# A two-layer convolution and selective-scan kernel: C multiplied four states at a time, the earlier sum added by TensorE, sampling weights in PSUM, and another order of loads

**Profiler page.** How to read it: one execution, slowest core, us unless ns; L and a number is a source line. 1 busy time by engine, 2 the same in 40 slices (tenths; PEclk the granted TensorE clock), 3 DMA queues, 4 the chain that set the end, 5 groups by cost and what they waited for, 6 DMA issues and landing times. The chain is left out here.

```text
span 38204.0 us, 599791 instructions
## 1 busy us (share of the span) xinstructions
PE 26852.8 (70%) x136872; PEld 17958.9 (47%) x136872; DVE 34045.3 (89%) x32935; ACT 26033.4 (68%) x62708; POOL 29493.2 (77%) x17524
## 2 busy tenths in 40 slices
PE   4477777677767777677767777667777677766666
PEld 3345554455535555354543555445554455534443
DVE  2279997999979999699997999889997999979999
ACT  0058885688848888488874888668885688845554
POOL 6659995799939999299983999659994799936665
PEclk7689988898888988889888898888888898887777
DMA  3346664566645666466654666556664566644444
GB/s 108 93 147 193 197 198 149 179 195 197 198 136 190 196 196 199 134 191 196 197 188 143 192 197 198 173 157 193 196 198 143 185 195 196 198 129 154 159 161 155
DMA packets 3067301, 6684.44 MB, mean 175 GB/s; under 512 B 645626, under 2 KB 1424348, under 8 KB 3058532
## 3 DMA queue, kind: packets, MB, share of 16 engines
q1 hardware_dynamic: 2624228, 5467.96, 44.1%
q0 software_dynamic: 442368, 1208.55, 11.3%
HBM read 6049.07 MB, written 625.80 MB: 175 GB/s over the span
## 5 line engine op out<-in xcount | busy, mean ns | idle before, releaser
L1391 POOL TENSOR_TENSOR f_hc<-f_hs,f_hc 128x1024 f32<-128x1024 f32 x8192 | 19702.5, 2405 | 1893.6 <-DVE f_hs L1317 1777.0
L1317 DVE TENSOR_TENSOR_SCAN f_hs<-f_da,f_hs,f_pb 128x512 f32<-128x512 f32 x15872 | 19693.8, 1262 | 0.0
L1219 ACT ACTIVATE f_da<-f_dt,aneg 128x512 f32<-128x512 f32 x16384 | 10923.6, 714 | 5082.8 <-DVE f_hs L1317 5048.1
L1078 PE MATMUL f_pb<-f_parts,sel 96*128 96x512 bf16 x16384 | 6719.7, 426 | 8125.2 <-DVE f_hs L1317 7982.5
L1334 DVE TENSOR_TENSOR f_pb<-f_pb,f_dtu 128x1024 f32<-128x1024 f32 x8192 | 9869.2, 1205 | 428.3 <-PE f_pb L1078 427.5
L1379 POOL DMA_INDIRECT f_g<-table,f_now x8064 | 8439.9, 1047 | 2281.8 <-issue 1186.2
L1089 PE MATMUL f_py<-ident,f_hc 128*128 128x128 f32 x65536 | 9904.3, 301 | 239.1 <-DVE f_ybuf L1324 205.3
L1089 PEld LDWEIGHTS f_py<-ident,f_hc 128*128 128x128 f32 x65536 | 8832.8, 157 | 1313.7 <-issue 654.5
L1238 ACT ACTIVATE f_g<-f_g,f_wrow 128x64 f32<-128x64 f32 x32256 | 8384.2, 334 | 0.0
L1078 PEld LDWEIGHTS f_pb<-f_parts,sel 96*128 96x128 bf16 x16384 | 1616.1, 101 | 12145.3 <-DVE f_hs L1317 11739.0
L1115 PE MATMUL f_pcv<-f_smp,f_wc 128*64 128x128 f32 x16128 | 3059.7, 341 | 29.6 <-ACT f_smp L1246 29.1
(11 more groups left out here) (193 smaller groups left out, 20268.7 us busy)
## 6 DMA issues: line engine op xcount, KB each, us to landing
f_hc<-crows SPq DMA_DIRECT2D x8192, 512.0 KB, 3.9
ysum<-f_ybuf SPq DMA_DIRECT2D x1024, 256.0 KB, 4.1
f_ybuf<-ysum SPq DMA_DIRECT2D x768, 256.0 KB, 4.2
f_g<-table,f_now POOLq DMA_INDIRECT x8064
table<-a_rows SPq DMA_DIRECT2D x32, 2112.0 KB, 15.5
gatebuf<-e_gate SPq DMA_DIRECT2D x256, 256.0 KB, 2.1
h_sm<-ysum SPq DMA_DIRECT2D x224, 256.0 KB, 3.0
h_gate<-gatebuf SPq DMA_DIRECT2D x224, 256.0 KB, 2.9
```

What stands on the lines that cost most here:

```text
L1078: last = pe.matmul(pb[:, 2 * (p % 2) + j, :], sel[:, n:n + 1].to_broadcast([96, P]), parts[:, x.slot, :], start=True, stop=True)
L1219: act.activation(da[:, n % 4, :], dt[:, x.slot, :], ACT.Exp, scale=keep["aneg"][:, x.k * DST + n:x.k * DST + n + 1])\
L1317: dve.tensor_tensor_scan(turn(hs[:, n, :], x), turn(da[:, at, :], x), turn(pb[:, at, :], x), 0.0 if begins else hs[:, n, last_col:last_col ...
L1391: pool.tensor_tensor(hc[:, p, :], hs[:, 2 * p:2 * p + 2, :].rearrange("p a b -> p (a b)"), hc[:, p, :], ALU.mult).then_inc(s["hc_ready"], 1)
```

**Starting point.**

| what | before |
|---|---|
| median of 3 runs (lowest to highest) | 38213.5 us (38212.32 to 38214.61) |
| profiled execution, its span | 38205.82 us, 38204.0 us |
| busy: PE, DVE, ACT, POOL (GpSimd) | 70%, 89%, 68%, 77% |
| DVE scans, L1317 | x15872, 1262 ns each |
| PE MATMUL f_pf<-xm,wdt, L1064: half a chunk (256 columns, fp32) | x4096, 494 ns each |
| DMA f_hc<-crows (rows of C) | x8192 of 512 KB, 3.9 us to landing |
| 128 chunks of scans of image 0, for scale | from about 2270 us to 6240 us of the span |
| stage_gather_conv, image 0 | from about 150 us to 1800 us of the span |

**Computes.**

```python
x = x + deform_conv(_gn(x))                      # layer 0: 9 taps, bilinear, x 64 channels
# layer 1, on _gn(x): conv, group norm, silu -> y; layer norm, in_proj, depthwise conv, silu -> xm, gate z
xs = stack(xm, xm transposed, both flipped)      # K = 4 directions, L = 16384 steps, 128 channels
def step(hst, inp):                              # 16 states per channel
    u, d, Bc, Cc = inp
    hst = hst * jnp.exp(d[..., None] * A) + (d * u)[..., None] * Bc[:, :, None, :]
    return (hst, jnp.einsum('bkdn,bkn->bkd', hst, Cc))
_, ys = lax.scan(step, h0, (u_t, dt_t, B_t, C_t))
# the four directions are added, layer norm, gate, out_proj, + xb + y, + x
```

**Patch.** In the scans GpSimd multiplies four states by C with one instruction of 2048 columns, the rows of C for them come with one DMA of 1 MB, and TensorE adds four pairs later instead of three. The earlier sum is added to `py` by a TensorE product of the identity and `ybuf`; `add_y` on VectorE is gone, and ScalarE copies `py` for all directions. In `stage_gather_conv` ScalarE copies the sampling weights of four rows into PSUM, VectorE reads them there, and the transposes go through four PSUM banks by thirds of a row instead of two buffers of three banks. In the output stage the three small constants come first, those of the convolution last with a semaphore of their own, and `base` is loaded behind the last turn.

```diff
@@ stage_gather_conv
-        ptr = ctx.enter_context(nc.psum_tensor(fresh("b_ptr"), [P, 2, 3 * N], F32))
+        ptr = ctx.enter_context(nc.psum_tensor(fresh("b_ptr"), [P, 4, N], F32))
+        pw = ctx.enter_context(nc.psum_tensor(fresh("b_pw"), [P, 2, N], F32))
...
-                            w = wts[:, bass.ds((R8 * i + r) * 4 * TAPS, 4 * TAPS)]
+                            w = pw[:, q, (r % R4) * 4 * TAPS:(r % R4 + 1) * 4 * TAPS]
+                            if r == q * R4:
+                                after(dve, s["w_ready"], 2 * i + q + 1)
                             dve.tensor_tensor(v, v, w[:, :, None].to_broadcast([P, 4 * TAPS, C]), ALU.mult)\
...
+                        of = wts[:, bass.ds((R8 * i + q * R4) * 4 * TAPS, R4 * 4 * TAPS)]
+                        after_apart(act, s["weighted"], R8 * (i - 1) + (q + 1) * R4, s["passed_act"])
+                        act.activation(pw[:, q, 0:R4 * 4 * TAPS], of, ACT.Copy).then_inc(s["w_ready"], 1)
...
@@ stage_scans
-    LAG = 3
-    SKIP = 5
+    LAG = 4
+    SKIP = 3
+    FOURS = PAIRS // 2
+    BEFORE_LAST = PAIRS - 2
...
                 def load_c(x, p):
-                    apart(sp, "sum_done", PAIRS * (x.g - 1) + p + 1)
-                    pair = io["crows"][x.slot][2 * p:2 * p + 2, :].rearrange("n t -> (n t)")
-                    sp.dma_start(hc[:, p, :], pair[None, :].to_broadcast([P, 2 * N])).then_inc(s[f"c_loaded{p}"], 16)
+                    apart(sp, "sum_done", PAIRS * (x.g - 1) + p + 2)
+                    four = io["crows"][x.slot][2 * p:2 * p + 4, :].rearrange("n t -> (n t)")
+                    to = hc[:, p:p + 2, :].rearrange("p a b -> p (a b)")
+                    sp.dma_start(to, four[None, :].to_broadcast([P, 4 * N])).then_inc(s[f"c_loaded{p // 2}"], 16)
...
-                        if p == 6 and x.turn_no:
+                        if p == 5 and x.turn_no:
                             load_prev(x)
-                        if coming.there:
-                            load_c(coming, p)
+                        if coming.there and p % 2 == 1:
+                            load_c(coming, p - 1)
...
                 def add_up(x, p):
-                    wait(pe, "hc_ready", PAIRS * x.g + p + 1)
+                    if p % 2 == 0:
+                        wait(pe, "hc_ready", FOURS * x.g + p // 2 + 1)
...
+                    if p == BEFORE_LAST and x.turn_no:
+                        wait(pe, f"yprev_loaded{x.slot}", 16 * (x.half - LCH // 2))
+                        last = pe.matmul(py[:, :], ident[:, :], ybuf[:, x.slot, :], start=False, stop=False,
+                                         skip_group_check=True)
                     last.then_inc(s["sum_done"], 1)
...
-                        if p == LAG - 1 and before.there and before.turn_no == 0:
+                        if p == LAG - 1 and before.there:
                             keep_y(before)
...
-                def add_y(x):
-                    wait(dve, "sum_done", PAIRS * (x.g + 1))
-                    wait(dve, f"yprev_loaded{x.slot}", 16 * (x.half - LCH // 2))
-                    dve.tensor_tensor(ybuf[:, x.slot, :], ybuf[:, x.slot, :], py[:, :], ALU.add)\
-                        .then_inc(s["y_ready"], 1)
...
-                        wait(pool, "scan_done", 2 * q + 2)
-                        wait(pool, f"c_loaded{p}", 16 * (x.g + 1))
-                        pool.tensor_tensor(hc[:, p, :], hs[:, 2 * p:2 * p + 2, :].rearrange("p a b -> p (a b)"),
-                                           hc[:, p, :], ALU.mult).then_inc(s["hc_ready"], 1)
+                        if p % 2 == 1:
+                            wait(pool, "scan_done", 2 * q + 2)
+                            wait(pool, f"c_loaded{p // 2}", 16 * (x.g + 1))
+                            four = hc[:, p - 1:p + 1, :].rearrange("p a b -> p (a b)")
+                            pool.tensor_tensor(four, hs[:, 2 * p - 2:2 * p + 2, :].rearrange("p a b -> p (a b)"),
+                                               four, ALU.mult).then_inc(s["hc_ready"], 1)
...
@@ stage_output_beside_conv
+                for dst, src in ((cst, io["onorm"]), (avg, io["gn_avg"]), (wo, io["wo"])):
+                    sp.dma_start(dst[:, :], src).then_inc(s["cst_loaded"], 16)
                 load_cols(0)
...
-                for dst, src in ((avg, io["gn_avg"]), (wo, io["wo"]), (cst, io["onorm"]), (avg2, io["grp_avg"]),
-                                 (wb, io["wb"]), (ccst, io["cst"])):
-                    sp.dma_start(dst[:, :], src).then_inc(s["cst_loaded"], 16)
                 load_gate(0)
                 load_old(0)
+                for dst, src in ((wb, io["wb"]), (avg2, io["grp_avg"]), (ccst, io["cst"])):
+                    sp.dma_start(dst[:, :], src).then_inc(s["conv_cst_loaded"], 16)
...
-                    if i == TURNS - 3:
+                    if i == TURNS - 1:
                         for half in range(2):
                             sp.dma_start(base[half * C:(half + 1) * C, :],
...
-                act.wait_ge(s["cst_loaded"], 16 * 6)
+                act.wait_ge(s["cst_loaded"], 16 * 3)
                 squares(0)
...
```

More of the change, by code:

```diff
@@ L362, in stage_gather_conv @@
         xout = sb("xout", [C, 2, N])
-        ptr = ctx.enter_context(nc.psum_tensor(fresh("b_ptr"), [P, 2, 3 * N], F32))
+        ptr = ctx.enter_context(nc.psum_tensor(fresh("b_ptr"), [P, 4, N], F32))
+        pw = ctx.enter_context(nc.psum_tensor(fresh("b_pw"), [P, 2, N], F32))
         pcv = ctx.enter_context(nc.psum_tensor(fresh("b_pcv"), [P, 2, N], F32))
         names = ("cst_loaded", "now_ready", "weighted", "turned", "samples_ready", "conv_ready", "sum_ready") \
-            + ("xin0", "xin1", "out0", "out1", "passed")
+            + ("xin0", "xin1", "out0", "out1", "passed", "w_ready", "passed_act")
         with phase(nc, *names) as (block, sems):
@@ L369, in stage_gather_conv @@
             gathered = keep["gathered"]
+            THIRD = TAPS // 3
             xin_loaded, stored = sems[7:9], sems[9:11]
@@ L398, in _ @@
                         for r in range(q * R4, (q + 1) * R4):
-                            after_apart(pool, s["turned"], R8 * i + r, s["passed"])
+                            after_apart(pool, s["turned"], 3 * (R8 * i + r + 1) - 1, s["passed"])
                             for tap in range(TAPS):
@@ L431, in _ @@
                 after(pe, s["cst_loaded"], 16)
-                pe.sem_inc(s["turned"], R8 - 1)
+                pe.sem_inc(s["turned"], 3 * R8 - 1)
                 @turns(pe, STEPS)
@@ L438, in _ @@
                             after(pe, s["weighted"], R8 * i + r + 1)
[L439 to L447, removed]
+                            for third in range(3):
+                                n = 3 * r + third
+                                after(pe, s["samples_ready"], 3 * R8 * i + n + 1)
+                                for tap in range(third * THIRD, (third + 1) * THIRD):
+                                    for col in range(2):
+                                        at = tap * PATCH + col * P
+                                        to = (tap % THIRD) * P
+                                        last = pe.matmul(ptr[:, n % 4, to:to + P], g[:, r, at:at + P],
+                                                         ident[:, :], start=(col == 0), stop=(col == 1),
+                                                         is_transpose=True)
+                                last.then_inc(s["turned"], 1)
+                        after(pe, s["samples_ready"], 3 * (R8 * i + (q + 1) * R4) + 4)
                         after(pe, s["sum_ready"], 2 * i)
@@ L455, in _ @@
             def _(act):
-                act.sem_inc(s["samples_ready"], 2)
+                act.sem_inc(s["samples_ready"], 4)
                 @turns(act, STEPS)
@@ L459, in _ @@
                     for q in range(2):
+                        of = wts[:, bass.ds((R8 * i + q * R4) * 4 * TAPS, R4 * 4 * TAPS)]
+                        after_apart(act, s["weighted"], R8 * (i - 1) + (q + 1) * R4, s["passed_act"])
+                        act.activation(pw[:, q, 0:R4 * 4 * TAPS], of, ACT.Copy).then_inc(s["w_ready"], 1)
                         for r in range(q * R4, (q + 1) * R4):
[L461 to L464, removed]
+                            for third in range(3):
+                                n = 3 * r + third
+                                after(act, s["turned"], 3 * R8 * i + n + 3 * R8)
+                                src = ptr[:, n % 4, 0:THIRD * P].rearrange("p (t x) -> p t x", x=P)
+                                to = smp[:, q, third * THIRD:(third + 1) * THIRD, (r % R4) * P:(r % R4 + 1) * P]
+                                act.activation(to, src, ACT.Copy).then_inc(s["samples_ready"], 1)
 def stage_conv_groupnorm(nc, io, keep, img, y, base):
@@ L898, in stage_scans @@
                  "crow_stored", "y_stored0", "y_stored1", "yprev_loaded0", "yprev_loaded1") \
-            + tuple(f"c_loaded{p}" for p in range(PAIRS)) \
```

(17 more changed lines are left out.)

**Predicted.** VectorE and GpSimd together were taken to bound the scans, GpSimd the gather stage. From 38213.5 us, 385 (scans), 190 (gather stage) and 105 (output stage) were subtracted, giving about 37530 us, range 37250 to 37900 us.

**Effect.** The edit cost 0.83% of the run time.

The changed kernel takes 38532.08 us (median of 4 runs, 38525.56 to 38533.62) against 38213.46 us before (4 runs). The ratio is 1.0083 with a 95% interval of 1.0066 to 1.0101: 319 us are lost, where 683 us of gain were forecast.

What follows compares the result with a forecast made beforehand.

Steps and rivals of the forecast that it cites:

- the step that failed: Scans: GpSimd's four-state product was weighed by GpSimd's time and TensorE's slack; no cost to VectorE was counted.
- TensorE's slack: Scans: TensorE gets about 1 us more; the lag of four pairs leaves a 4.7 us product over a microsecond of slack.
- The earlier sum off VectorE: Scans: VectorE loses a 0.66 us addition in three of four directions; 0.5 us a chunk over 768 chunks, about 385 us.
- GpSimd's saving: Scans: one product of 2048 columns beats twice 2.42 us by a guessed 0.1 to 0.2 us, four times a chunk.
- must shrink too: Scans: GpSimd has little room beside VectorE, so its work too must get shorter for the chunk to gain.
- Weights in PSUM: Gather stage: weighings reading PSUM no longer hold up gathers; 128 weighings x 1.5 us, about 190 us back.
- Constants first: Output stage: ScalarE no longer starts 30.6 us late; perhaps 15 us in each of seven images, about 105 us.
- the path to slower: Scans: late four-state products make TensorE wait before the next B rows; 0.7 us a chunk, 1024 times, near 38600 us.

**Why the prediction was wrong.**

The forecast was 37530 us, faster; the measured time is 38532 us, 0.8% slower than before.

- **The main cause, and the step that failed.** The prediction took GpSimd's product of four states as a matter of GpSimd's own time and of TensorE's slack behind it, and put what it costs VectorE at nothing, without a reason. What it did was to hold VectorE. dt*u, the product of dt and the scan's input on VectorE once a chunk, has both inputs in SBUF and waits until a GpSimd product under way has ended. The product is now 4.57 us long instead of 2.41 us, and 1016 of the 1024 dt*u began under one, on average 1.08 us before its end; before, none did. dt*u grew from 859 to 1815 ns, 979 us over the 1024 chunks. With one product per pair again, and all the rest of the change kept, the kernel took 37487 us and dt*u 875 ns: the four-state product costs 1045 us. Of these, 963 us are dt*u and 315 us VectorE's wait for B, less 321 us that the sum for dt then costs. With the long products kept and dt*u alone moved half a pair later, where 588 of the 1024 begin under no product, the kernel took 37854 us: 678 us back, for 704 us less of dt*u.
- **A sign, a small one, was in the trace before.** The prediction used the hold in one direction only, in the gather stage, where a gather beside an all-SBUF product of VectorE took 2.53 us instead of 0.95 us, and there it said that an operand in PSUM avoids it. In the scans the other all-SBUF operation of a chunk, the sum for dt, showed the hold of VectorE: 260 of its 1024 began under a product, took 1.11 us on average instead of 0.66 us and ended 0.57 us behind the product. That is 0.12 us a chunk, small enough to miss in a mean of 774 ns. dt*u itself gave no such sign. None began under a product, and its mean of 859 ns is that of two lengths, about 1.05 us in the two directions that read `xm` by columns and 0.66 us in the other two. What the prediction had to ask is where a product of 4.57 us would lie in the chunk, and that dt*u would begin under it.
- **The rule of the Trainium skill, beside the trace.** The Trainium skill, on the page "SBUF — State Buffer", section "SBUF: two separate sides", says that VectorE and GpSimd take a pair of SBUF ports for a whole instruction, that a VectorE operation with two SBUF inputs needs it against a GpSimd operation that reads SBUF, and that "the other fully blocks". The trace agrees: a dt*u that began at 5014.67 us, 0.99 us before the end of a product, ended 0.56 us after it, and scans and products with an operand in PSUM keep 1.26 and 1.20 us beside it.
- **The earlier sum off VectorE: right.** 385 us were expected in the scans, 0.5 us in each of 768 chunks; with the addition put back on VectorE the kernel took 38905 us, 373 us more.
- **GpSimd's saving: right in kind, worth nothing.** A fixed part of 0.1 to 0.2 us per product was guessed; 0.24 us is what the rows show (twice 2405 ns less 4571 ns). GpSimd then waited 3277 us ahead of its products instead of 1894 us, nearly all of it for VectorE's scans. That GpSimd "must shrink too" did not hold either: with one product per pair, 2387 ns each, the stretches from the first to the last scan of an image were 353 us shorter than before.
- **Weights in PSUM: right.** 190 us expected, 197 us measured by the start of the next stage; the mean of 1152 gathers there fell from 1118 to 945 ns, which is 198 us. The other layout of the transposes in this stage was not run apart; the shorter gathers account for the whole gain.
- **Constants first: right, too small.** 105 us expected, 150 us measured in the output stages of seven images, about 21 us each. The later load of `base` is in this sum and was not run apart.
- **TensorE's slack: the path to slower that was named is not the one that happened.** It was said that TensorE would wait for late products, that a chunk would grow by 0.7 us and the kernel end near 38600 us. That this is close to the measured 38532 us is chance: TensorE waited 47.5 us for products over the whole span. B did come later, and VectorE waited 639 us instead of 428 us for it. With one product per pair this is 324 us, without TensorE's extra product 623 us: it comes with the four-state product, not with the sum.

The parts together: 1045 - 373 - 197 - 150 = 325 us, against 319 us measured. The four were not all measured in the same way, so some tens of us can hide in the sum. What is left for the lag of four pairs and the 1 MB loads of C is about nothing, by difference; neither was run alone.

**What stays open** is why B comes later behind four-state products. The wait has one place: 615 of the 639 us, and 424 of the 428 us before, are ahead of the third product of B in a chunk, and image 7, whose scans carry no sampling for a next image, has 2 us of it. One instance in the changed kernel shows a way. The stretches (us, busy us of each engine, TensorE's granted clock, DMA share, GB/s) and the timeline in them:

```profile
5019.00:5021.00 2.00, 1.23 (x10) 1.10 (x10) 2.00 (x3) 1.86 (x5) 1.21 (x1) 1.00 1.01 348
5021.00:5023.00 2.00, 2.00 (x10) 1.49 (x9) 2.00 (x2) 1.63 (x6) 2.00 (x1) 0.57 0.88 268
5023.00:5025.00 2.00, 2.00 (x11) 1.50 (x10) 1.41 (x3) 1.78 (x5) 1.85 (x2) 0.58 0.64 247
```
```profile
5001.68 0.82 PE L1127 MATMUL f_ptr<-ident,f_g 128*128 128x128 f32 x6
...
5022.59 1.54 PE L1127 MATMUL f_ptr<-ident,f_g 128*128 128x128 f32 x6
5023.92 0.98 PE L1094 MATMUL f_pb<-f_parts,sel 96*128 96x512 bf16 x2
...
5024.94 1.23 DVE L1351 TENSOR_TENSOR f_pb<-f_pb,f_dtu 128x1024 f32<-128x1024 f32 x1 [0.59 <-PE f_pb L1094]
```

The six transposes took 1.54 us where the granted clock was 0.57, near the lower level of 1.2 GHz, and 0.82 us at another time, where it was 1.00; the rows of B came behind them and VectorE stood 0.59 us. Over the span the clock was 0.847 here, 0.857 before and 0.868 with one product per pair. Whether the clock made B late, or VectorE's standing lowered the clock, was not separated.

**What to carry to other kernels.**

Before lengthening an instruction of GpSimd, list VectorE's operations whose inputs are all in SBUF and look where in the period they fall: in these runs each that met a GpSimd product waited for its end. The four products of four states saved GpSimd about 1 us a chunk (4 x 0.24 us), which it spent waiting, and cost VectorE, the engine that bounds, almost 1 us a chunk in dt*u alone. Where both engines are nearly full, keep GpSimd's pieces short, place VectorE's all-SBUF operations where GpSimd has nothing long under way, or give them an operand in PSUM (run here in the gather stage only). A bundle of changes is worth splitting: this one held 725 us of gain (the kernel with one product per pair, against the kernel before) and 1045 us of loss.

**What the runs showed of the hardware that was not expected.**

- VectorE's product of two SBUF operands (128x512, fp32) takes 0.66 us by itself when both are read in order, and 1.05 us when one is read by columns (a step of 128 elements). Read in order it took 1.55 us when it began 0.99 us before the end of a GpSimd product; read by columns it took 1.98 us on average in the first direction of image 0. The trace books the wait as busy time of the waiting instruction (1024 of them have 0.3 us of idle before them in all), so a busy VectorE (98% in the third direction of image 0) is not a VectorE at work.
- The hold goes both ways. With dt*u moved behind the product, it kept its 0.66 us and the gather that began 0.03 us ahead of it took 1.54 us instead of 0.95 to 0.98 us; a GpSimd product that began 0.16 us after the sum for dt took 4.91 us instead of 4.55 us. Not every gather is held: one that began 0.43 us ahead of the sum for dt kept its 0.94 us.
- GpSimd's product of 2048 columns takes 4.57 us and that of 1024 columns 2.40 us: all but proportional, so that joining two gave only 5% of GpSimd's product time.
